# Two skip terms on GpSimd, and a new order of the products in a selective scan

**Profiler page.** One profiled execution on the slowest core, in us unless ns is written; L12 is line 12 of the kernel. 1 busy time (PEld: TensorE's weight loads), 2 busy tenths in 40 slices (PEclk: granted clock), 3 DMA queues, 4 the chain that ended last, 5 costly groups with the idle time before them and its releaser, 6 DMA issues.

```text
span 192.3 us, 5349 instructions
## 1 busy us (share of the span) xinstructions
PE 173.9 (90%) x2304; PEld 98.5 (51%) x2304; DVE 125.1 (65%) x200; ACT 113.4 (59%) x179; POOL 41.1 (21%) x45
## 2 busy tenths in 40 slices
PE   7989997997799997999899987788999999999982
PEld 7423322321133325567286425477788787786720
DVE  1075989999999977732623524948658768753321
ACT  5269979999932543200475276465654636537892
POOL 2003421244400000000000000355554455433000
PEclk9999999699999999699999999999999999999998
DMA  6930000000000000000000001343333111100003
GB/s 200 349 163 0 0 3 0 0 0 0 2 2 3 0 0 0 0 0 3 0 0 0 3 0 55 103 115 95 107 93 107 36 37 39 32 18 3 3 0 109
DMA packets 9846, 8.08 MB, mean 42 GB/s; under 512 B 864, under 2 KB 8544, under 8 KB 9824
## 3 DMA queue, kind: packets, MB, share of 16 engines
q1 hardware_dynamic: 6304, 6.11, 9.8%
q10 hardware_dynamic: 3520, 1.64, 3.0%
HBM read 6.70 MB, written 1.05 MB: 40 GB/s over the span
## 4 chain that ended last, share of the span: by engine, by line
PE 60%; DVE 15%; ACT 12%; issue 8%; ACTq 3%; DVEq 0%
PE ps L930 6%; PE ps L936 6%; PE ps L1312 6%; PE ps L1331 5%; PE ps L1335 4%; DVE bt L632 4%; DVE xc L639 4%; PE ps L1349 3%; PE ps L993 3%; ACTq L304 3%; PE ps L1297 3%; PE ps L981 2%; PE ps L1204 2%; PE ps L948 2%; PE ps L1221 2%
## 5 line engine op out<-in xcount | busy, mean ns | idle before, releaser
L365 POOL TENSOR_TENSOR xbuf<-xbuf,nmx 128x400 f32<-128x400 f32 x32 | 27.0, 852 | 95.4 <-DVE nmx L882 94.7
L1046 PE MATMUL ps<-yb,cs 128*128 128x512 f32 x32 | 17.5, 673 | 0.8 <-DVE b L709 0.4
L882 DVE TENSOR_REDUCE nmx<-xbuf 128x4 f32<-128x400 f32 x32 | 17.7, 559 | 0.0
L873 DVE TENSOR_TENSOR xbuf<-ps,bias 128x400 f32<-128x400 f32 x32 | 16.8, 566 | 1.1 <-PE ps L1297 0.9
L1312 PE MATMUL ps<-cs,xbuf 128*100 128x128 f32 x128 | 17.4, 278 | 0.1
L572 ACT ACTIVATE xbuf<-ps 100x512 f32<-100x512 f32 x32 | 17.2, 589 | 0.2
L930 PE MATMUL ps<-cs 128*128 128x128 f32 (+1 forms) x50 | 16.4, 439 | 0.0
L993 PE MATMUL ps<-ud,we 64*64 64x512 f32 x80 | 12.9, 695 | 2.3 <-DVE yb L649 1.8
L1312 PEld LDWEIGHTS ps<-cs,xbuf 128*100 128x100 f32 x128 | 13.3, 128 | 2.3 <-POOL xbuf L365 0.9
L541 ACT ACTIVATE lsum<-ps 128x64 f32<-128x64 f32 x15 | 3.3, 221 | 16.7 <-PE ps L1335 16.7
L936 PE MATMUL ps<-xbuf,wkx 128*128 128x512 f32 x24 | 12.2, 656 | 0.0
(11 more groups left out here) (220 smaller groups left out, 329.8 us busy)
## 6 DMA issues: line engine op xcount, KB each, us to landing
xbuf<-xrows SPq DMA_DIRECT2D x4, 272.0 KB, 4.6
GC<-vrows ACTq DMA_DIRECT2D x16, 50.0 KB
GC<-vrows SPq DMA_DIRECT2D x16, 50.0 KB
ud<-vrows SPq DMA_DIRECT2D x16, 50.0 KB
ud<-vrows ACTq DMA_DIRECT2D x16, 50.0 KB
bias<-rpbx SPq DMA_DIRECT2D x1, 600.0 KB, 8.1
wl<-wlate SPq DMA_DIRECT2D x1, 566.5 KB, 7.3
cs<-consts SPq DMA_DIRECT2D x1, 538.0 KB, 6.3
```

Source lines behind the costliest of these rows:

```text
L365: pool.tensor_tensor(s3, s3, nmx[:, n % 4, :].unsqueeze(2).to_broadcast([P, TPG, NK]), ALU.add).then_inc(s_sub, 1)
L873: dve.tensor_tensor(sbS[:, n % 4, :].rearrange("p (b k) -> p b k", b=2), bank(2 * ab, 2).rearrange("p (b k) -> p b k", b=2)[:, :, 0:2 * NK ...
L882: dve.tensor_reduce(nmx[:, n % 4, :], sbS[:, n % 4, :].rearrange("p (m k) -> p m k", k=NK), AX.X, ALU.max, negate=True).then_inc(s_max, 1)
L1046: last = mm(bank(ACC[jp] + hf), w("ident"), yv[:, rows[hf], :], start=(g % ND == 0), stop=(g % ND == ND - 1), skip_group_check=True)
```

**Timings so far.**

| | before |
|---|---|
| time, median of 3 (lowest, highest) | 194.6 us (192.43, 195.25) |
| the profiled execution | 194.13 us |
| its span | 192.3 us |
| mean granted TensorE clock | 0.979 |
| busy: PE, DVE, ACT, POOL | 173.9, 125.1, 113.4, 41.1 us |
| chain that ended last, by engine | PE 60%, DVE 15%, ACT 12%, issue 8% |
| GpSimd, sum in the last layer (L365), 128x400, x32 | 852 ns each |
| 24 to 37 us: DVE busy, ACT busy, POOL busy | 12.08, 11.80, 3.27 of 13.00 us |
| 37 to 48 us: the same | 11.00, 10.94, 3.94 of 11.00 us |
| 48 to 67 us: the same | 18.93, 10.22, 2.15 of 19.00 us |

**Reference program.**

```
xb, z = split(x @ Win);  xb = silu(conv(xb) + conv_b)
xs = stack([xf, xf[..., ::-1], xt, xt[..., ::-1]])        # four directions; xt: rows and columns turned
dt, Bs, Cs = split(xs @ Wxproj)
delta = softplus(dt @ dt_weight + dbias)                   # per direction
xc[l] = exp(delta[l] * A) * xc[l-1] + delta[l] * u[l] * B[l]
y = xc * C + u * D                                         # u * D is the skip term
yz = (y0 + y1 + y2 + y3) * silu(z)                         # the gate; then layernorm and @ Wout
```

**Modification.** The skip terms of images 2 and 3, each one operation of VectorE (scaling and sum together), become a scaling and a sum each on GpSimd, with an intermediate array (xn, which a later layer uses). VectorE reads out group 0 behind the scan of group 1, and the copies of wcen and b0 stand behind the read-out of group 1. On TensorE both gate_in stand ahead of the first read_gain, and read_gain(2) behind the two write_gain. The convolutions of images 2 and 3 write to banks 0 and 1 in place of 2 and 3; they wait for the activations that read those banks, and gate_in(1) waits for none of them any more.

```diff
@@ -139,6 +139,7 @@
         xc = sb("xc", [P, 2, L])
         yb = sb("yb", [P, 2, L])
         woutg = sb("woutg", [P, DI])
+        skt = xn = sb("xn", [P, L])
         wcen = sb("wcen", [P, DI])
         b0 = sb("b0", [P, 1])
         yz = sb("yz", [P, 2 * L])
@@ -264,7 +264,7 @@
         groups = [(i, 0) for i in range(ND)] + [(i, 1) for i in reversed(range(ND))]
         LAST = len(groups) - 1
 
-        CONV, ZB, FB, BB = (0, 1, 2, 3), (6, 2), (4, 2), (6, 6, 6, 2)
+        CONV, ZB, FB, BB = (0, 1, 0, 1), (6, 2), (4, 2), (6, 6, 6, 2)
         C_DONE = (1, 3, 2, 4, 5, 6, 7, 8)
         CB = (0, 6, 0, 6, 0, 6, 0, 6)
         ACC, CEN = (4, 2), (4, 2)
@@ -348,7 +348,16 @@
             for b in (2, 3):
                 pool.wait_ge(s_u, 2 * (b + 1))
                 pool.tensor_copy(ud[DI:P, b, :], ud[0:DI, b, ::-1]).then_inc(s_ur, 1)
-            pool.wait_ge(s_duS, 2)
+            for b in (2, 3):
+                if b == 2:
+                    pool.wait_ge(s_ur, NB)
+                else:
+                    pool.wait_ge(s_sk, 1)
+                v = ud[:, b, ::-1] if b % 2 else ud[:, b, :]
+                pool.tensor_scalar(skt[:, :], v, w("dpar", c0=b, c1=b + 1), None, ALU.mult).then_inc(s_skt, 1)
+                pool.wait_ge(s_skt, b - 1)
+                pool.tensor_tensor(duS[:, :], duS[:, :], skt[:, :], ALU.add).then_inc(s_sk, 1)
+            pool.wait_ge(s_sk, 2)
             turn(duN, duS).then_inc(s_duN, 1)
             pool.wait_ge(s_GT, 1)
             pool.wait_ge(s_bt, 4)
@@ -694,21 +703,20 @@
             for g in range(LAST):
                 scan(g)
                 if g == 1:
+                    read_out(0)
                     dve.wait_ge(s_wl, 16)
                     dve.tensor_scalar(woutg[:, :], w("wout"), w("gam0"), None, ALU.mult).then_inc(s_wg, 1)
                     dve.wait_ge(s_ur, 3)
                     input_gain(2)
                     dve.wait_ge(s_ur, 4)
                     input_gain(3)
-                    dve.wait_ge(s_duT, 1)
-                    skip(2, duS, duS).then_inc(s_duS, 1)
-                    dve.wait_ge(s_duS, 1)
-                    skip(3, duS, duS).then_inc(s_duS, 1)
+                drive(g + 1)
+                if g >= 1:
+                    read_out(g)
+                if g == 1:
                     dve.wait_ge(s_prep, 1)
                     dve.tensor_copy(wcen[:, :], bank(4)[:, 0:DI]).then_inc(s_prepsb, 1)
                     dve.tensor_copy(b0[:, :], bank(4)[:, DI:DI + 1]).then_inc(s_prepsb, 1)
-                drive(g + 1)
-                read_out(g)
                 if g == 4:
                     gate(0, 0)
                     gate(0, 1)
@@ -932,6 +940,8 @@
             def convolve(b):
 
                 pe.wait_ge(s_x[b], 16)
+                if b >= 2:
+                    pe.wait_ge(s_u, 2 * (b - 1))
                 for kx in range(3):
                     last = mm(bank(CONV[b]), wkx[:, kx, :], xr[:, b, :, kx:kx + IMG], start=(kx == 0), stop=(kx == 2))
                 last.then_inc(s_conv, 1)
@@ -940,8 +950,6 @@
 
                 if jp == 0:
                     pe.wait_ge(s_G, 2)
-                else:
-                    pe.wait_ge(s_u, 2 * NB)
                 for par in range(2):
                     for b in (2 * jp, 2 * jp + 1):
                         r = DI * (b % 2)
@@ -1007,7 +1015,7 @@
 
                 i, jp = groups[g]
                 if g == 0:
-                    pe.wait_ge(s_u, 4)
+                    pe.wait_ge(s_u, 2 * NB)
                 if g == 1:
                     pe.wait_ge(s_G, 3)
                 if g >= 2:
@@ -1023,7 +1031,7 @@
 
             def skips(jp, v):
 
-                pe.wait_ge(s_duS, 2)
+                pe.wait_ge(s_sk, 2)
                 if jp == 0:
                     pe.wait_ge(s_duN, 1)
                 for hf in range(2):
@@ -1080,12 +1088,12 @@
             convolve(2)
             write_gain(1)
             convolve(3)
-            read_gain(0)
             gate_in(0)
             gate_in(1)
-            read_gain(2)
+            read_gain(0)
             write_gain(2)
             write_gain(3)
+            read_gain(2)
             read_gain(1)
             step_size(2)
             step_size(3)
```

More of the change, by code:

```diff
@@ L184, in build @@
         fb1 = sb("fb1", [P, 1])
-        xn = sb("xn", [P, L])
         qt = yz[:, 0:HALF]
@@ L223, in build @@
         s_uT = sem("s_uT")
-        s_aexp, s_A, s_duA, s_duT, s_duS, s_duN = (sem("s_aexp"), sem("s_A"), sem("s_duA"), sem("s_duT"),
-                                                   sem("s_duS"), sem("s_duN"))
+        s_aexp, s_A, s_duA, s_duT, s_sk, s_skt, s_duN = (sem("s_aexp"), sem("s_A"), sem("s_duA"), sem("s_duT"),
+                                                          sem("s_sk"), sem("s_skt"), sem("s_duN"))
         s_wg, s_prep, s_prepsb = sem("s_wg"), sem("s_prep"), sem("s_prepsb")
```

**After the run.** Change in run time: +1.0%.

The changed kernel takes 195.55 us (median of 20 runs, 193.79 to 198.69) against 194.3 us for the kernel before (20 runs, 192.2 to 198.38). The ratio is 1.010 with a 95% interval of 1.007 to 1.013, so it is about 1.9 us slower. The ratio is made of undisturbed runs alone, so it is not the ratio of the two medians (1.006). The predicted time was 193.6 us, with the sign the other way; the measured time lies just inside the upper end of the range, 195.6 us.

A forecast was written before the change was run, and what follows sets the result against it. VectorE was taken as the engine in use without pause, ScalarE right behind. Of VectorE's 3.9 us saving (2.59 + 1.28), 1.0 us reaches the end, GpSimd's work absorbed: 194.6 us becomes 193.6 us, range 191.9 to 195.6 us.

The forecast's parts named there:

- ScalarE comes 1.0 us earlier: C product of 1.09 us goes behind the gate products; second gate activation (26.22 us) and ScalarE's work to 47.4 us come earlier.
- VectorE's saving counts only as far as ScalarE's: Before the fifth scan (47.45 us), which needs ScalarE's exponential ending near 47.4 us; about 1.0 of 3.9 us reaches the end.
- VectorE loses 2.59 us of skips and 1.28 us of blocking: Two skips go, and the drive at 33.54 us takes 1.19 us instead of 2.47 beneath GpSimd's turn: 3.9 us saved.
- GpSimd's two scalings and two sums are 8.4 us from 25.3 us on and are absorbed: Scalings about 2.0 us each, sums 2.2 us each, overlapping VectorE's drives and scans; taken as costing nothing.
- the 2.9 us of waiting for the exponential: Before the fifth scan: the part of VectorE's 3.9 us saving expected to become a wait for ScalarE.
- The slower case that the prediction named: GpSimd's 8.4 us overlap stretches VectorE 1.28 us per 1.97 us: 5.5 us cost against 3.9 saved, ending near 196.2 us.

**Why the prediction was wrong.**

The change made the kernel 1.0% slower (1.007 to 1.013) where 1.0 us of gain was forecast. The main cause is that the scalings, sums and turns (transposed copies) on GpSimd read SBUF and hold up VectorE's operations on two SBUF arrays: the three drives, the products that VectorE makes ahead of the third, fourth and fifth scan, took 3.03, 3.31 and 2.77 us in place of 2.47, 1.19 and 1.19 us, 4.26 us more. A small scaling on VectorE, of woutg, was held too and took 0.85 us more. That outweighs the 2.59 us of the two skips and 0.89 us of pauses that went away, and leaves the fifth scan and the end of the layer 1.63 and 1.66 us later. With the skips put back on VectorE alone, all drives took 1.2 us, the fifth scan came 2.67 us earlier than in the changed kernel, and the kernel took 0.9994 of the time before (0.9949 to 1.0039). With the same scalings and sums added as dead work to the kernel before, its fifth scan came 3.64 us later; with eight fills on GpSimd, 8.02 us in all, which read nothing, 0.22 us later. That the measured time lies inside the predicted range, if only just, is luck: the change went the other way.

Point by point:

- **ScalarE comes 1.0 us earlier,** as TensorE makes the gate's products ahead of the first C product. Right: it came 1.01 us earlier against the first scan.
- **VectorE's saving counts only as far as ScalarE's,** whose exponential the fifth scan needs. Right as a limit: with the two skip terms left out altogether VectorE waited 1.52 us for the exponential and gained 1.03 us, no more than with the skips on VectorE. But the limit was never reached, because VectorE arrived later and not earlier.
- **VectorE loses 2.59 us of skips and 1.28 us of blocking,** the excess of a drive beneath GpSimd's turn. The 2.59 us were right. The 1.28 us were not: the turn that had held the first drive gave way to a sum, which held it longer (3.03 us against 2.47 us).
- **GpSimd's two scalings and two sums are 8.4 us from 25.3 us on and are absorbed,** that is, their overlap with VectorE's drives and scans was put at no cost. This is the step that failed. They took 2.85, 2.36, 3.70 and 2.89 us, 11.8 us in all (10.4 us where unheld, as a scaling took 2.85 us and not 2.0), and began at 27.23 us, since the second scan, moved ahead of the read-out, held GpSimd's copies of the reversed images (4.61 us in place of 2.63 us). The turn behind it ended at 42.37 us in place of 35.09 us, and the next turn, which before ran beneath a read-out from PSUM and cost VectorE about 0.1 us, got in ahead of the third drive. VectorE's operations were stretched by 5.1 us more than before (4.26 and 0.85 us), and no wait was left to take that up: the 2.9 us of waiting for the exponential, which the prediction expected, did not occur. The row that showed the price was in hand: one drive beneath one turn had cost 1.28 us.
- **The slower case that the prediction named.** It took that 1.28 us for every 1.97 us of GpSimd's work, 5.5 us in all against 3.9 us saved, so 1.6 us net and 196.2 us. The mechanism and the net were right, against 1.63 us measured at the fifth scan. Counted in the same way, with the old 1.28 us among what is saved, the stretch was 6.4 us and the saving, with the 0.89 us of pauses, 4.8 us: both sides were too low by 0.9 us, and that they cancel is luck. The mechanism stood in the prediction as the unlikely case.

The Trainium skill, page "SBUF — State Buffer", section "Who interferes with whom", states the mechanism: "A DVE instruction with two SBUF inputs contends with a GpSimd instruction that reads SBUF", not with one that only writes it. The traces agree: two skips beneath GpSimd's fills took 2.60 us together, and 5.10 us beneath a sum and a scaling. The same section of the Trainium skill says that the order of issue decides who blocks; here the first drive took 1.22 us when issued 0.15 us ahead of the turn, and 2.47 us when issued 0.42 us behind it. The page "GPSIMD Engine Reference" of the Trainium skill, section "Engine selection", puts an elementwise operation with two inputs at about twice VectorE's time; the sum took 2.36 us against 1.19 us for a drive of the same size, which agrees.

What stays open: with the skips on VectorE, the new order gains 1.03 us at the fifth scan and 0.48 to 0.52 us at the end of the layer in two profiles, both with a granted clock of 0.82 from 37 to 48 us; with the skip terms left out and the clock at 1.00 there it was 1.02 us at the end of the layer. The timed runs do not resolve any of it (0.9994, 0.9949 to 1.0039). And of the 1.9 us, 1.66 us are seen in the layer; the rest is within the interval.

**What to carry to other kernels.**

In these traces work moved from VectorE to GpSimd was free beneath operations of VectorE that read one of their arrays from PSUM (two input products took 2.34 us beneath a scaling, 2.35 us without it). It was not free beneath operations on two SBUF arrays, nor beneath a small scaling from SBUF to SBUF. Before moving it, lay GpSimd's new instructions, with their full durations and from the point where its queue really comes free, beside VectorE's list, and charge each operation on two SBUF arrays that they meet with the rest of the GpSimd instruction. Look also at what then stands behind them in GpSimd's queue: a turn that was harmless at its old place may land on the critical operation.

**What the runs showed of the hardware.**

- The blocking goes both ways and, for sums and turns, by whole instructions. A turn (1.97 us alone) that began within 0.1 us of a scan of 2.27 us took 4.13 us, and still ran ahead of VectorE's next drive (2.77 us). So did turns of 3.80 and 4.00 us behind a scan in two other runs (drives of 2.71 and 2.90 us): in these traces VectorE's next operation did not go ahead of one of GpSimd that was waiting.
- Scans are held too: 4.20 us in place of 2.28 us beneath a sum.
- GpSimd's scaling of 128x1024 took 2.85 us even where it met little (its copy takes 1.97 us), but seems to hold VectorE only at its start: in the changed kernel a scan at 34.85 us ran in 2.27 us while the scaling went on until 36.32 us. A drive that began 0.92 us behind the start of a scaling took 1.26 us in another run. That is read from the traces, not tested.
- A small scaling on VectorE from SBUF to SBUF (128x64) takes 0.22 us, but 1.02 to 1.07 us beneath GpSimd's fills or scaling, and 1.91 us beneath a turn. So fills do hold this one, though not the operations on two arrays. The page "SBUF — State Buffer" of the Trainium skill, same section, names `tensor_scalar` among the operations that can take both ports of VectorE and so contend with GpSimd; the row agrees.
